# Stencil and y matmuls in 64x32 tiles of the array, magnitude in SBUF, modes and gradient in one program

## The edit

- The stencil (`gradient` before) is made of matmuls with 64 rows and 32 columns of weights. Output phase e lies in one half of the partitions; `close` takes the inputs of the same half, `far` those of the other. The weights `near` = 1 join phases only across the halves (the line of the table below), so `close` has no `near` = 1. The two halves of the array are given different PSUM banks: while `far` writes derivative 0, `close` writes derivative 1, and the other way about, kept apart by far_done and close_done.
- y takes 64 rows too. g lies in place in the half that made it, high and low part in two planes, and y multiplies all four pairs of parts. Its matmuls stand between those of the stencil, and it alternates between two PSUM buffers.
- g is made of the modes of one channel in each half, in float32, in `make_g`: four groups ahead of the first steps, the others one per unit. The transfers between halves and GpSimd's copies go.
- The magnitude is taken in place in SBUF (`ssum`); `mps` goes.
- A unit is one group with 16 blocks (18 before: four groups with four blocks), so each of 16 units has a top step.
- The high and low parts of x have 4 buffers (3 before); the stencil lags by 7 steps (5 before), the result by 9 (7).
- modes_pass and gradient_pass are one program; the modes are kept as float32, not split. All five first units are loaded without waiting for a step.

```diff
 def make_g(g):
-    need(pe, g_lo_done, g - len(banks) + 1)
-    for table in (ew_lo, ew_hi):
-        last = T.matmul(banks[g % len(banks)],
-                        t["modes"][:, GROUP * g:GROUP * (g + 1)].rearrange("r c v m -> r (c v m)"),
-                        table[:], start=table is ew_lo, stop=table is ew_hi)
-    last.then_inc(g_ps, 1)
+    for odd in range(GROUP):
+        rows = slice(odd * SIDE, (odd + 1) * SIDE)
+        for e in range(2):
+            last = T.matmul(g_bank(g)[e * SIDE:(e + 1) * SIDE, odd, 0:2 * UP],
+                            modes[rows, GROUP * g + odd].rearrange("r v m -> r (v m)"),
+                            ew_t[rows, e * 2 * UP:(e + 1) * 2 * UP], start=True, stop=True)
+        last.then_inc(g_ps, 1)
...
-def y(s):
+def y(s, k, a):
...
-    for k in range(SUBS):
-        at = slice(k % HALF * GROUP * UP, (k % HALF + 1) * GROUP * UP)
-        terms = [(part, g, block) for part in range(2) for g, block in s.terms(k)]
-        for i, (part, g, block) in enumerate(terms):
-            eh_at = (part * (BLOCKS + PACK) + block) * ROWS
-            for e in range(PH):
-                last = T.matmul(y_bank(s)[e * ROWS:(e + 1) * ROWS, k // HALF, at], eh_t[:, eh_at:eh_at + ROWS],
-                                gt[:, g * GROUP:(g + 1) * GROUP, e], start=i == 0, stop=i == len(terms) - 1)
+    at = slice(k % HALF * GROUP * UP, (k % HALF + 1) * GROUP * UP)
+    terms = [(g, block, b) for g, block in s.terms(k) for b in range(2)]
+    for i, (g, block, b) in enumerate(terms):
+        eh_at = (a * (BLOCKS + PACK) + block) * ROWS
+        for e in range(PH):
+            rows = slice(e // 2 * SIDE, (e // 2 + 1) * SIDE)
+            last = T.matmul(yps[s.two][e * ROWS:(e + 1) * ROWS, k // HALF, at],
+                            eh_t[rows, eh_at:eh_at + ROWS],
+                            gt[rows, b, GROUP * g:GROUP * (g + 1), e % 2 * UP:(e % 2 + 1) * UP],
+                            start=a == i == 0, stop=a == 1 and i == len(terms) - 1)
...
-def gradient(s, half):
+def stencil(s, half, d, part, near, across, first=False, last=False):
     kinds = [(slice(k, k + 1), k) for k in range(HALF)] if s.top and half == 0 else [
         (slice(0, HALF), 2 if s.strip else 1)]
...
+    for e in range(PH):
+        side = (e < PH // 2) == across
+        rows, cols = slice(side * SIDE, (side + 1) * SIDE), slice(e * ROWS, (e + 1) * ROWS)
+        u = 1 if not near else 2 if e >= PH // 2 else 0
+        for subs, v in kinds:
+            src = part[rows, s.deep, half * HALF + subs.start:half * HALF + subs.stop, :, u:u + UP]
+            ins = T.matmul(gps[half][cols, d, subs.start * GROUP * UP:subs.stop * GROUP * UP],
+                           hmat[rows, v, d, near, cols], src.rearrange("p b c u -> p (b c) u"),
+                           start=first and subs.start == 0, stop=last and subs.stop == HALF)
+    return ins
...
+def half_step(s, half, new):
+    k = half * HALF
+    if s is not None:
+        need(pe, sq_done, 2 * s.number + half - 1)
+        if half == 0:
+            pe.wait_ge(hi_done, s.number + 1)
+    far(s, half, 0, phi, 0, first=True)
+    close(s, half, 1, phi, first=True)
+    far(s, half, 0, phi, 1)
+    if s is not None and half == 0:
+        pe.wait_ge(lo_done, s.number + 1)
+    close(s, half, 1, plo)
+    far(s, half, 0, plo, 0)
+    y(new, k, 0)
+    far(s, half, 0, plo, 1)
+    y(new, k, 1)
+    if s is not None:
+        pe.wait_ge(close_done, 2 * s.number + half + 1)
+    far(s, half, 1, phi, 0)
+    y(new, k + 1, 0)
+    far(s, half, 1, phi, 1)
+    y(new, k + 1, 1)
+    far(s, half, 1, plo, 0)
+    if s is not None:
+        pe.wait_ge(far_done, 2 * s.number + half + 1)
+    close(s, half, 0, phi)
+    far(s, half, 1, plo, 1, last=True)
+    close(s, half, 0, plo, last=True)
...
 def magnitude(s):
     act.wait_ge(sum_done, 2 * s.number + 2)
-    if mag_bank(s) is mps:
-        need(act, out_done, s.number)
-    A.activation(mag_bank(s)[:], ssum[:, s.two].rearrange("p (h v) -> p h v", h=2),
-                 ACT.Sqrt, bias=t["eps"][:], scale=1.0 / (4 * 9 * LIFT) ** 2).then_inc(mag_done, 1)
+    A.activation(ssum[:, s.two, part], ssum[:, s.two, part], ACT.Sqrt, bias=t["eps"][:],
+                 scale=1.0 / (4 * 9 * LIFT) ** 2).then_inc(mag_done, 1)
...
+for n in range(STEADY, STEPS + LAG_GRAD):
+    half_step(lagged(n, LAG_GRAD), 0, lagged(n, 0))
+    if ends_unit(lagged(n, 1)):
+        ghost_columns(lagged(n, 1))
+    if late_g(n):
+        pe.wait_ge(x1_done, n)
+        make_g(late_g(n))
+    half_step(lagged(n, LAG_GRAD), 1, lagged(n, 0))
```

More of the change, by code:

```diff
@@ new lines, with __init__, terms @@
+class Step:
+    def __init__(self, number):
+        self.number = number
+        self.unit, self.lane = divmod(number, LANES)
+        self.strip = self.unit == UNITS
+        self.slot, self.two, self.deep = self.unit % XSLOTS, number % 2, number % PARTS
+        self.ghosts = self.lane + 1 if self.unit == 0 else LANES + self.unit
+        self.top = self.unit < FULL and self.lane == 0
+        if self.strip:
+            self.pieces = [(slice(k, k + 1), None) for k in range(SUBS)]
+        elif self.unit >= FULL:
+            first = ((self.unit - FULL) * LANES + self.lane) * PAIR
+            self.pieces = [(slice(k * LAST, (k + 1) * LAST), first + k) for k in range(PAIR)]
+            self.of = [(first + k // LAST, LANES * SUBS + k % LAST) for k in range(SUBS)]
+        else:
+            self.pieces = [(slice(0, SUBS), self.unit)]
+            self.of = [(self.unit, self.lane * SUBS + k) for k in range(SUBS)]
+    def terms(self, k):
+        return [(k * PACK + j, BLOCKS + j) for j in range(PACK)] if self.strip else [self.of[k]]
@@ new lines, with gradient_pass @@
+PARTS = 4
+LAG_HI, LAG_LO, LAG_GRAD, LAG_MAG, LAG_OUT, LAG_LOAD = 5, 6, 7, 8, 9, 2
+STEADY = 11
+EARLY_G = 4
+LATE_LANE = 1
+def gradient_pass(nc, sb, ps, sem, x_tiles, x_strip, tab, out, out_top, out_strip, t):
+    ident, onerow, ws_t, wy_t, pick, sel, wt, xs, m0, xbd = (
+        t[n] for n in ("ident", "onerow", "ws", "wy", "pick", "sel", "wt", "xs", "m0", "xbd"))
+    xb, ew_t, eh_t, hmat, ghost_t = (t[n] for n in ("xb", "ew", "eh", "hmat", "ghost"))
+    BANK = MODES // 2
+    HALF_COLS = HALF * GROUP * UP
+    STEPS = UNITS * LANES + 1
+    steps = [Step(n) for n in range(STEPS)]
+    with ExitStack() as gr:
+        modes = sb("modes", [P, C, 2, MODES], at=gr)
+        mixes = sb("mixes", [P, MS, QU, C], at=gr)
+        comb = sb("comb", [RI, MODES, C], at=gr)
+        prod = sb("prod", [P, MODES, C], at=gr)
+        dc, dc_square = sb("dc", [P, C], at=gr), sb("dc_square", [P, C], at=gr)
+        dc_mask = sb("dc_mask", [P, 1], at=gr)
+        sxy, dc_shift, dc_mean, dc_energy, energy, y_root = (
+            sb(n, [P, GROUPS], at=gr) for n in ("sxy", "dc_shift", "dc_mean", "dc_energy", "energy", "y_root"))
+        v1, root, inv, r1, tmp, y_scale = (
+            sb(n, [P, GROUPS], at=gr) for n in ("v1", "root1", "inv1", "r1", "tmp1", "y_scale"))
+        totals = sb("totals", [P, 2, GROUPS], at=gr)
+        scales = sb("scales", [P, 3, GROUPS], at=gr)
+        strip_scales_t = sb("strip_scales", [P, 3, SUBS], at=gr)
+        masked = sb("masked", [P, 3, SUBS, PACK], at=gr)
+        MEAN, LIFTED, UNSCALE = range(3)
+        gt = wt[:].rearrange("p s q d -> p (s q d)").bitcast(F16).rearrange("p (b c v) -> p b c v", b=2, c=C)
+        phi, plo = (sb(n, [P, PARTS, SUBS, GROUP, UG], F16, at=gr) for n in ("phi", "plo"))
+        sq = [sb(f"sq{half}", [P, 2, HALF_COLS], at=gr) for half in range(2)]
+        ssum = sb("ssum", [P, 2, 2 * HALF_COLS], at=gr)
+        y_banks, grad_banks = ps("y_banks", [P, 4, 512], gr), ps("grad_banks", [P, 4, 512], gr)
+        yps = [y_banks[:, 2 * i:2 * i + 2] for i in range(2)]
+        gps = [grad_banks[:, 2 * i:2 * i + 2] for i in range(2)]
+        mixed_ps = y_banks[:].rearrange("p b (s u x d) -> p (b s) u x d", s=MS // 4, u=QU, x=QX)
+        small_totals, small_energy = y_banks[:, 0], y_banks[:, 1]
+        x_in = [sem(f"x_in{i}") for i in range(XSLOTS)]
+        x_out = [sem(f"x_out{i}") for i in range(XSLOTS)]
+        ew_in, late_in = sem("ew_in"), sem("late_in")
@@ new lines, in gradient_pass, with back_of, g_bank, late_g @@
+        far_done, close_done = sem("far_done"), sem("close_done")
+        mag_done, out_done = sem("mag_done"), sem("out_done")
+        def back_of(v, half):
+            return grad_banks[:, 2 * v + half].rearrange("r (m d) -> r d m", d=C)
+        def g_bank(g):
+            return (gps[0], gps[1], yps[1], gps[0])[g] if g < EARLY_G else yps[LATE_LANE % 2]
+        def late_g(n):
+            unit, lane = divmod(n - 1, LANES)
+            g = unit + EARLY_G // 2
+            return g if lane == LATE_LANE and EARLY_G <= g < GROUPS else None
@@ new lines, in inner, with in_columns, scale_of, lagged @@
+        def inner(s, subs):
+            return xb[:, s.slot, s.lane, subs, :, 1:1 + UP].rearrange("p b c u -> p (b c) u")
```

(114 more changed lines are left out.)

786 lines of the change are left out of this document (273 added, 513 removed).

## What the kernel has to compute

```python
# x: (8, 512, 512, 32) float32, W: (32, 32, 32, 32)
x = x + spectral(gn(x), W)      # layer 0
x = x + gradient(gn(x))         # layer 1
# gn: group norm over H, W and 2 channels (16 groups), no affine
def spectral(x, W):
    low = rfft2(x, axes=(1, 2))[:, :32, :32]
    return irfft2(pad(einsum('bxyc,xycd->bxyd', low, W)), s=(512, 512))
def gradient(x):                # per channel
    p = average_pool_3x3(x)     # 'SAME', true counts
    return sqrt(sobel_x(p)**2 + sobel_y(p)**2 + 1e-6)
```

## The kernel as it stood

| | before |
|---|---|
| time, median of 3 (lowest to highest) | 520.95 us (517.89 to 521.53) |
| span of the profiled execution, slowest core (all cores) | 500.9 us (494.9 to 500.9) |
| PE busy | 450.8 us (90%), 8506 matmuls |
| DVE busy | 399.0 us (80%) |
| ACT busy | 335.7 us (67%) |
| POOL busy | 209.3 us (42%) |
| DMA | 116.03 MB, mean 232 GB/s |
| chain that ended last | stencil matmuls 45%, y matmuls 12% of the span |

### One profiled run, no edit

One profiled execution on the slowest core, in us unless ns is written; L12 is line 12 of the kernel. 1 busy time (PEld: TensorE's weight loads), 2 busy tenths in 40 slices (PEclk: granted clock), 3 DMA queues, 4 the chain that ended last, 5 costly groups with the idle time before them and its releaser, 6 DMA issues.

```text
span 500.9 us, 19255 instructions; the slowest of 8 cores (494.9 to 500.9 us)
## 1 busy us (share of the span) xinstructions
PE 450.8 (90%) x8506; PEld 271.1 (54%) x8506; DVE 399.0 (80%) x514; ACT 335.7 (67%) x374; POOL 209.3 (42%) x189
## 2 busy tenths in 40 slices
PE   0687799897897989999999999999999999999982
PEld 0122233346775655556796566765557755555531
DVE  1676897893787869888888888988888788889665
ACT  1000121313483578988889898898888889899795
POOL 2300000000261545565556655556555655556464
PEclk9977899997978999999999999999999999999997
DMA  8999999995957676777776777777787668843234
GB/s 245 344 319 344 341 343 332 340 349 183 277 171 176 186 218 170 235 245 230 231 214 208 247 204 243 224 237 229 190 268 225 206 192 259 244 136 110 82 112 158
DMA packets 29283, 116.03 MB, mean 232 GB/s; under 512 B 6240, under 2 KB 8560, under 8 KB 26768
## 3 DMA queue, kind: packets, MB, share of 16 engines
q1 hardware_dynamic: 28816, 114.13, 73.0%
q0 software_dynamic: 384, 0.67, 0.5%
HBM read 78.47 MB, written 34.21 MB: 225 GB/s over the span
## 4 chain that ended last, share of the span: by engine, by line
PE 60%; DVE 5%; issue 3%; ACT 2%; POOL 1%; POOLq 0%; DVEq 0%; ACTq 0%
PE gps L1006 45%; PE yps L984 12%; DVE xb L1127 2%; DVE gt L1163 1%; POOL ssum L925 1%; DVE plo L1147 1%; ACT phi L1068 1%; PE yps L958 1%; ACT mps L1089 1%; PE gps L943 1%; DVE xb L1157 1%; PE yps L943 0%; ACT sq L1077 0%; PE mps L984 0%; DVE xb L1136 0%
## 5 line engine op out<-in xcount | busy, mean ns | idle before, releaser
L925 POOL TENSOR_TENSOR ssum<-sq 128x512 f32<-128x512 f32 x146 | 188.9, 1296 | 155.5 <-ACT sq L1077 148.4
L1077 ACT ACTIVATE sq<-gps 128x1024 f32<-128x1024 f32 x146 | 148.1, 1019 | 37.4 <-PE gps L1006 37.0
L1006 PE MATMUL gps<-phi,hmat 128*32 128x512 f16 (+1 forms) x2592 | 155.9, 362 | 3.0 <-ACT sq L1077 2.5
L1006 PE MATMUL gps<-plo,hmat 128*32 128x512 f16 (+1 forms) x2592 | 156.0, 360 | 0.8 <-issue 0.8
L1127 DVE SCALAR_TENSOR_TENSOR xb<-yps,y_unscale,xb 128x1024 f32<-128x1024 f32 (+1 forms) x78 | 90.8, 1173 | 36.3 <-PE yps L984 36.2
L1006 PEld LDWEIGHTS gps<-plo,hmat 128*32 128x32 f16 x2592 | 74.4, 97 | 56.5 <-issue 2.0
L1147 DVE SCALAR_TENSOR_TENSOR plo<-xb,lift,phi 128x1040 f16<-128x1040 f32 (+1 forms) x80 | 99.5, 1252 | 6.0 <-ACT phi L1068 5.9
L467 DVE BATCH_NORM_STATS2 bn<-xb 128x6 f32<-128x512 f32 x120 | 72.6, 678 | 31.9 <-DMA xb<-x_rows 31.9
L1006 PEld LDWEIGHTS gps<-phi,hmat 128*32 128x32 f16 x2592 | 71.7, 97 | 43.6 <-ACT sq L1077 4.5
L1157 DVE SCALAR_TENSOR_TENSOR xb<-xb,mean,mps 128x1024 f32<-128x1024 f32 (+1 forms) x78 | 90.9, 1173 | 1.2 <-ACT mps L1089 1.2
L1068 ACT ACTIVATE phi<-xb,lift 128x1040 f16<-128x1040 f32 (+1 forms) x80 | 84.6, 1068 | 9.3 <-DVE xb L1136 9.3
(11 more groups left out here) (151 smaller groups left out, 196.2 us busy)
## 6 DMA issues: line engine op xcount, KB each, us to landing
xb<-x_tiles SPq DMA_DIRECT2D x72, 520.0 KB, 5.5
out_units<-xb SPq DMA_DIRECT2D x288, 113.8 KB
xb<-x_rows SPq DMA_DIRECT2D x15, 2048.0 KB, 19.7
wt_t<-w_dram SPq DMA_DIRECT2D x2, 2048.0 KB, 27.2
xb<-x_rows SPq DMA_DIRECT2D x2, 1024.0 KB, 17.6
gt<-gt SPq DMA_DIRECT2D x8, 128.0 KB, 2.4
gt<-gh SPq DMA_DIRECT2D x8, 128.0 KB, 2.4
xb<-x_strip SPq DMA_DIRECT2D x1, 520.0 KB, 6.0
```

The lines of the kernel that those rows point to most:

```text
L925: nc.gpsimd.tensor_tensor(ssum[:, s.two, half * HALF_COLS:(half + 1) * HALF_COLS], sq[half][:, 0], sq[half][:, 1], ALU.add).then_inc(sum_d ...
L1006: last = T.matmul(gps[half][cols, d, subs.start * GROUP * UP:subs.stop * GROUP * UP], hmat[:, v, d, near, cols], src.rearrange("p b c u -> ...
L1077: A.activation(sq[half][:], gps[half][:], ACT.Square).then_inc(sq_done, 1)
```

## A guess before measuring

The prediction took TensorE to bound the kernel before, and ScalarE and VectorE after the change. Steady steps 13 us, start 12, less 5 given back, made 20 us, less a few where units begin: 504 us, range 488 to 526.

## Measured

The kernel after took 620.07 us (median of 4, 615.52 to 623.67) against 520.12 us before (median of 4, 517.89 to 521.53): ratio 1.20, 95% interval 1.175 to 1.228, so 20% slower. The ratio is taken only from runs in which neither die was held back by a lower granted clock, so it differs a little from the quotient of the medians, 1.19.

The account below looks back on a forecast made before the run.

Parts of the forecast that it names:

- TensorE bounds the steady stage of the kernel before: From about 160 us on: TensorE busy 99.89 of 100 us, 4.43 us a step, against ScalarE 3.98 and VectorE 3.82.
- eight matmuls run at once instead of four: Stencil and y matmuls: half the rows each, zero quarter dropped, so columns a step fall from 4.27 to 3.41 us.
- The strongest rival: Matmuls start no closer than 26.6 ns; 12,448 need 331 to 349 us, kernel 540 us; slower by over 1% got 0.15.
- Then ScalarE and VectorE bind: Steady stage after the change: these two engines, no longer TensorE, limit the step, at 4.1 us at least.
- With imperfect overlap I take 4.25: Steady stage: 4.25 us a step after the change, which is 73 x 0.18 = 13 us less.
- The magnitude in SBUF was put at 1368 ns: VectorE reading the magnitude from SBUF: 1368 against 1268 ns, the cost of its other all-SBUF operation.
- the 4.1 us that were to bound the step: Steady stage: least step time on ScalarE and VectorE, with about 0.2 us a step for g on both.
- The 10 to 14 us less at the start: Start of the stencil stage: four g remain and y starts after one; late g and longer pipeline give back about 5.
- 16 g of two 0.43 us matmuls: Kernel before: these, with their moves, stood between 138.59 us and the steady stage at 160 to 165 us.

## Looking back

### Why the prediction was wrong

The forecast was 504 us (488 to 526), with 0.70 for faster; measured were 620.07 against 520.12 us. The main cause: the change raised TensorE's weight loads and matmuls between the first and the last stencil matmul from 7,720 to 12,636 pairs, and the fetch of its instructions, 256 (128 pairs) at a time, takes 4.4 us a round on average in this kernel, so TensorE stood idle for 112.6 us where it had stood idle for 4.9, and that stage grew from 334.9 to 439.6 us (mean of the cores). With nothing changed in the kernel before but each stencil matmul of 512 columns cut into two of 256, it went from 517.1 to 593.4 us and stopped in the same way. With half of the stencil's columns gone and all instructions kept the kernel still took 612.0 us; with the same columns gone and 3,888 pairs with them it took 534.6 us.

Step by step:

- That TensorE bounds the steady stage of the kernel before, at 4.43 us a step, was right, and before the change the limit cost next to nothing: 128 pairs took 5.5 us to run, longer than a round of the fetch.
- That eight matmuls run at once instead of four, with 3.41 us of columns a step, held while instructions were there. These windows of the kernel after (TensorE's busy time and matmuls, granted clock, share of DMA, GB/s) each run from one resumption to the next stop:

```profile
299.28:303.75 4.47, 4.47 (x127) 0.62 0.84 251
305.06:308.01 2.95, 2.95 (x128) 1.00 0.39 147
309.16:312.21 3.05, 3.05 (x127) 1.00 0.69 170
313.70:316.68 2.98, 2.98 (x128) 1.00 0.25 74
```

  At the full clock 128 pairs take 3.0 us, 23 ns each, against 21.3 ns by columns (3.41 us / 160). The strongest rival, that matmuls start no closer than 26.6 ns and the kernel takes 540 us, had the right side for another reason: here they start 23 ns apart. Its 540 us were 80 too few. The Trainium skill ("TensorEngine Tiling (Array Packing)", Instruction Overhead) gives each matmul about 60 cycles of overhead; at 2.4 GHz that would be an estimated 25 ns between matmuls if none of it were overlapped, and the 23 ns measured here with eight tiles in use lie a little under it.
- The step that failed is "Then ScalarE and VectorE bind. ... With imperfect overlap I take 4.25", in us a step; the stage took 6.0 (439.6 / 73). Bringing in the instructions was put at nothing: the pairs were counted and only their spacing on the engine was priced, and that in the rival alone. Three parts of the fetch's round can be read from the trace of after, as medians: 1.6 us from a resumption to the next fetch's start, 1.1 us for the fetch, 1.4 us until TensorE goes on; together 4.1 us, which is the median round. The mean round of 4.4 us against the 3.0 us in which 128 pairs run leaves 1.4 us idle, which for 12,636 / 128 = 99 rounds would be 139 us; 112.6 us were measured, as the pairs of the stage took longer than 3.0 us for 128, which fills a part of the wait (24.2 ns each on average at the full clock, and 37 in the stretches at a lower one). The Trainium skill ("Runtime: NRT & Kernel Launch", Instruction fetch mechanics) says that a sequencer refills its memory in blocks of 16 KiB, 256 instructions, by a DMA queue of its own while it runs the block before. The trace agrees: 16,384 bytes a fetch, stops at multiples of 128 pairs. The same section calls the cost of crossing a block mostly hidden; the kernel before bears that out (4.9 us idle), and the kernel after does not (112.6 us).
- The idle time cost a second time. Between 200 and 450 us the kernel before never left 2.4 GHz on any core; in the kernel after each core spent 13.7 to 34.1 us of it at 1.2 GHz, each time after a stop. The first window above shows it: 127 matmuls in 4.47 us at a clock of 0.62. By columns TensorE's busy time in the stage was to fall by 63 us (73 x 0.86); it fell by 3, from 330 to 327. About 21 of the missing 60 us are clock: 59 us of the busy time lay in stretches at 1.2 GHz or at a granted 0.81 (the latter on six of the cores, at the beginning of the stage above all), where a pair took 37 ns and not 24.2. Most of the rest is that 12,636 pairs at 24.2 ns are 305 us, 56 more than the 249 by columns (73 x 3.41), where the kernel before was 19 over its own (330 against 311).
- The magnitude in SBUF was put at 1368 ns for VectorE's last operation (the result, x plus magnitude), as for its other operation with both inputs in SBUF, which makes the low parts. The result took 1798 ns between 250 and 450 us, and GpSimd's sum 1637 ns for 1286:

```profile
L1057 DVE SCALAR_TENSOR_TENSOR xb<-xb,scales,ssum 128x1024 f32<-128x1024 f32 x33 | 59.3, 1798 | 0.0
```

  The two operations are not alike. Between 200 and 400 us, on all cores of the kernel after, the result took 1281 ns where no sum of GpSimd's ran beside it (122 times) and 2195 ns where one did (145 times); the low parts took 1361 ns with a sum beside them (251 times). What was mis-sized is thus the meeting of result and sum. Made alone in the kernel before, the magnitude in SBUF cost 20 us (537.5 for 517.1 us) and left VectorE full. So the 4.1 us that were to bound the step were too few. With the low parts' stencil matmuls left out of the kernel after, instructions were hardly short any more, VectorE was busy 98.6 of 100 us, and the kernel took 534.6 us: even without the main cause this change would hardly have been a gain.
- The 10 to 14 us less at the start did not come. From the first g to the first stencil matmul it took 16.0 us before and 17.1 us after (mean of the cores). Four g (transforms of the modes) stood there instead of 16, but TensorE stopped for 1.1 and 3.9 us in "issue" on the slowest core, each time with a fetch of its instructions ending 1.4 to 1.6 us before it went on, and its clock was 0.72 between 160 and 170 us. There was also less to win than the "16 g of two 0.43 us matmuls" say: only the first twelve of these 32 matmuls followed each other at 0.43 us, at a granted clock of 0.50; the others did at 0.23 us, at 1.00.

The rest of the change in the first g's place, 138.8 to 145.2 us on the mean of the cores, lies in the forward pass, whose work was not changed. On six cores the granted clock up to 120 us was lower than before (0.82 to 0.86), and their forward pass ended 6 to 9 us later; on the other two it was 0.96 and the pass ended at 107.3 us, as before. No run here tells why.

### What to carry to other kernels

Before matmuls are cut into more and smaller tiles, count the instructions: here 128 loads and matmuls took 3.9 to 4.4 us on average wherever TensorE could have run them faster, whatever the columns, so below about 30 to 34 ns a pair a faster array brought nothing. Stops marked "issue" at a constant number of instructions, with the instruction queue's records ending just ahead of the resumptions, are its sign. And an operand moved from PSUM to SBUF is to be priced by a run, or with room for contention, when GpSimd works in SBUF at the same time; another operation with both inputs in SBUF may not show that price.

### What the runs showed of the hardware that was not expected

- A round of TensorE's instruction fetch (256 instructions) took 4.4 us on average beside 166 GB/s of data and 3.9 us beside 52 GB/s; of it 1.1 us are the transfer and 1.4 us pass between its end and the next matmul, in both.
- Eight 64x32 tiles, with far and close in different PSUM banks, ran a pair of load and matmul in 23 ns over stretches of 128 at 2.4 GHz. With the 512-column stencil matmuls in 128x32 tiles cut into halves of 256, a pair took 29.5 ns at 2.4 GHz against 26.7 by columns.
- VectorE's result, with both inputs float32 in SBUF, and GpSimd's sum lengthen each other where they overlap: in the kernel after 1281 to 2195 ns for the result (without and with a sum beside it), and 1275 to 1778 ns for the sum (without and with the result or the low parts beside it). With the magnitude in PSUM the two met in nearly every step and took 1268 and 1287 ns. The Trainium skill ("SBUF — State Buffer", SBUF: two separate sides) has an operation of VectorE with two SBUF inputs and one of GpSimd take one shared port pair in turn, each holding it for its whole instruction. For the result the trace agrees in direction: 2195 ns with a sum beside it against 1281 without. For the low parts it does not: with a float32 and a float16 input, both in SBUF, they took 1374 ns in the kernel before where a sum ran beside them (342 of 357 times) and 1298 where none did, and with the magnitude in SBUF 1426 ns, though they overlapped a sum for 1374 ns on average. The measurement decides here; which property of the two operations makes the difference is open.
